# GpSimd begins the rope of the context when VectorE has written the second half's normalised rows of the first layer norm

### Which function is being tuned?

```
x = x + tanh(g_xattn[0]) * L0_xattn(layernorm(x), ctx)
x = x + tanh(g_ffn[0])   * L0_ffn(layernorm(x))          # 8 experts, top 2
x = x + tanh(g_xattn[1]) * L1_xattn(layernorm(x), ctx)
x = x + tanh(g_ffn[1])   * L1_ffn(layernorm(x))          # 16 experts, top 2, and a shared one
```

```
q_big  = rope(einsum('bshk,hkq->bshq', (hidden @ Wq.T), w_kc_q))     # 192 channels a head
kv_r   = rope(kv_c)                                                  # the rope of the context
scores = einsum(q_big @ W_qr, kv_r @ W_kr);  attn = softmax(scores)
ctx_c  = attn @ kv_r;  out = (ctx_c @ w_kc_kv) @ Wo.T
```

### What does the change do?

GpSimd gets one more wait ahead of the first operation of `rope_context`: for the semaphore of the normalised tiles that VectorE writes, at 4. `ln[0].before` is 0; VectorE raises this semaphore by 2 in the first half and by 2 in the second. Nothing is removed.

```
                 hd = DC // 2
                 pool.wait_ge(context_cols_loaded, 16 * 4)
+
+                pool.wait_ge(ln[0].xn, ln[0].before + 4)
                 step(kvT_s, kvT_s, for_batches(cosT_s[:], NB), ALU.mult)
                 step(kvTrot_s, kvTrot_s, for_batches(sinT_s[:], NB), ALU.mult)
                 pool.wait_ge(context_step, 2)
```

### What does the profiler show before the change?

The page is one execution under the profiler, slowest core; times in us unless marked ns, Lnnn a source line. Parts: engine busy times, 40 slices in busy tenths (PEclk is TensorE's granted clock), DMA queues, the critical chain, the costliest instruction groups (busy, mean ns, idle before and its releaser), DMA issues.

```text
span 534.4 us, 9206 instructions
## 1 busy us (share of the span) xinstructions
PE 471.6 (88%) x3230; PEld 391.1 (73%) x3230; DVE 390.0 (73%) x830; ACT 196.2 (37%) x375; POOL 176.6 (33%) x153
## 2 busy tenths in 40 slices
PE   4499999999999999999999899999999887999700
PEld 4377668667666799888889788887799776888600
DVE  6997899889889766689678757768846785655423
ACT  2233322233142531334332356654823510555400
POOL 4825011101104000455550024441352537653064
PEclk9889999999999999999999999999899987999955
DMA  8302202201310300001100533412311403558244
GB/s 275 111 1 78 80 1 78 78 5 73 137 61 17 135 2 1 0 20 41 59 2 1 201 111 118 145 33 90 118 60 32 159 0 75 144 153 127 97 127 129
DMA packets 20287, 42.43 MB, mean 79 GB/s; under 512 B 3392, under 2 KB 10816, under 8 KB 20256
## 3 DMA queue, kind: packets, MB, share of 16 engines
q1 hardware_dynamic: 18000, 35.85, 20.0%
q0 software_dynamic: 2256, 6.16, 5.4%
HBM read 35.85 MB, written 6.16 MB: 79 GB/s over the span
## 4 chain that ended last, share of the span: by engine, by line
PE 65%; DVE 15%; issue 10%; POOL 7%; DMA 2%; ACT 1%; POOLq 0%; SPq 0%; DVEq 0%; ACTq 0%
PE ps L583 12%; PE ps L584 11%; PE ps L585 11%; PE ps L735 8%; PE ps L631 3%; POOL fg L566 2%; PE ps L683 2%; POOL probs L440 2%; PE ps L996 2%; PE ps L591 2%; PE ps L1016 1%; POOL experts_split L462 1%; PE ps L641 1%; PE ps L1017 1%; PE ps L604 1%
## 5 line engine op out<-in xcount | busy, mean ns | idle before, releaser
L440 POOL TENSOR_TENSOR probs<-probs,rowrec 128x512 f32<-128x512 f32 x28 | 28.6, 1044 | 160.4 <-DVE rowrec L1546 160.2
L1100 ACT ACTIVATE PT_hi<-ps 128x512 fp32r<-128x512 f32 (+1 forms) x64 | 34.9, 604 | 53.6 <-PE ps L641 52.6
L583 PE MATMUL ps<-xs_hi,A_hi 128*128 128x512 f32 x128 | 52.5, 410 | 1.5 <-DVE xs_lo L1499 1.5
L584 PE MATMUL ps<-xs_lo,A_hi 128*128 128x512 f32 x128 | 50.4, 394 | 0.0
L585 PE MATMUL ps<-xs_hi,A_lo 128*128 128x512 f32 x128 | 50.2, 392 | 0.0
L1508 DVE TENSOR_TENSOR PT_lo<-ps,PT_hi 128x512 fp32r<-128x512 f32 (+1 forms) x64 | 40.4, 683 | 6.0 <-ACT PT_hi L1100 5.5
L462 POOL TENSOR_TENSOR experts_split<-experts_raw,experts_split 128x768 fp32r<-128x768 f32 (+1 forms) x16 | 29.3, 1844 | 29.0 <-ACT experts_split L1100 29.0
L583 PE MATMUL ps<-N_hi,PT_hi 128*128 128x256 f32 x128 | 36.4, 284 | 0.0
L558 POOL DMA_INDIRECT xg<-xn_rows,idx x31 | 29.5, 951 | 20.8 <-PE ps L996 10.0
L584 PE MATMUL ps<-N_lo,PT_hi 128*128 128x256 f32 x128 | 36.1, 282 | 0.0
L585 PE MATMUL ps<-N_hi,PT_lo 128*128 128x256 f32 x128 | 35.9, 281 | 0.0
(11 more groups left out here) (223 smaller groups left out, 1333.2 us busy)
## 6 DMA issues: line engine op xcount, KB each, us to landing
W<-attn SPq DMA_DIRECT2D x8, 704.0 KB, 4.2
W<-attn SPq DMA_DIRECT2D x8, 672.0 KB, 4.4
W<-attn SPq DMA_DIRECT2D x16, 320.0 KB, 4.4
y_rows<-yout SPq DMA_DIRECT2D x15, 256.0 KB, 3.1
WF<-ffn SPq DMA_DIRECT2D x8, 384.0 KB, 4.3
experts_raw<-ffn SPq DMA_DIRECT2D x2, 1536.0 KB, 7.1
experts_raw<-ffn SPq DMA_DIRECT2D x2, 1152.0 KB, 5.9
X<-x SPq DMA_DIRECT2D x4, 256.0 KB, 5.1
```

Source lines behind the costliest of these rows:

```text
L440: nc.gpsimd.tensor_tensor(part, part, rowrec[:, 4 * h:4 * h + 4, :].unsqueeze(3).to_broadcast([P, 4, 2, L]), ALU.mult).then_inc(s.p, 1)
L583: nc.tensor.matmul(dst, lhs[0], rhs[0], start=start, stop=False)
L584: nc.tensor.matmul(dst, lhs[0], rhs[1], start=False, stop=False)
L1100: return nc.scalar.activation(dst, src, ACT.Copy)
```

### What were the times without the change?

| | |
|---|---|
| median of 3 runs | 537.19 us (536.71 to 537.55) |
| profiled execution | 536.2 us, its span 534.4 us |
| PE busy | 471.6 us, 88% |
| DVE busy | 390.0 us, 73% |
| ACT busy | 196.2 us, 37% |
| POOL busy | 176.6 us, 33% |

### Did it help?

New time over old: 0.9871, so faster.

The changed kernel takes 530.26 us (median of 4 runs, 527.98 to 531.18) against 536.95 (4 runs, 535.86 to 537.55): ratio 0.9871, 95% interval 0.9836 to 0.9907. The profiled execution took 531.18 us, its span 529.3. Two later sets of runs of the same kernel gave 0.9845 (0.9788 to 0.9903) and 0.9874 (0.9817 to 0.9931). The forecast was 529.0.

The account below looks back on a forecast made before the run. TensorE, busy 88% of the span, was taken as the bound, with a 6.83 us hole behind VectorE. Its 9.8 us gain less 1.6 given back to GpSimd's late end made 8.2: 537.19-8.2 = 529.0 us, range 527.2 to 531.0.

Parts of the forecast that it names:

- (a): Second half of layer norm: without GpSimd's interference VectorE writes the normalised rows at 17.66 instead of 26.63, 9.0 us earlier.
- (b): TensorE in the opening: the 6.83 us hole and its half clock vanish, so it reaches the scores 9.8 us earlier.
- (c): GpSimd's moved rope ends at 33.0 and holds ScalarE's `G` copy; 1.6 us given back, scores 8.2 us earlier.
- (d): Behind the scores the chain repeats in the same order, so 8.2 us goes through to the end.
- the allowance for this: Bounds of the forecast: 0.5 us to either side for the medians, which spread 0.84 over three runs.
- PSUM operations held up too: Rival: VectorE's ropes also wait beside GpSimd's long operations; only 1.8 us saved, 535.4 us; chance 3%.
- the rule of the Trainium skill: VectorE and GpSimd lock a shared port pair, VectorE's own pair never waits; with it 8.2 us saved, without 1.8.
- The clock in the new gap: Rival: TensorE's clock falls in the 1.6 us gap before the scores, losing 1.8 us; 530.8 us; chance 5%.
- GpSimd not late: Rival: GpSimd doesn't hold the copies or works faster alone, so TensorE's 9.8 us count; 527.4 us; chance 5%.
- part given back in the loop: Rival: `vbd_lo` comes 3 us later against TensorE in the loop, losing 3 us; 532 us; chance 4%.
- VectorE's slowness not GpSimd's doing: Rival: layer-norm rows still come at 26.63 and GpSimd's rope ends at 42.0; 0.8 us slower, 538.0; chance 2%.
- the wait met already: Rival: GpSimd's new wait is satisfied by a count from the first half; nothing changes, 537.2 us; chance 1%.

Follow-up runs that it names:

- the later start: Changed kernel, but GpSimd's rope waits for the second half's last `xs_lo` instead of the normalised rows: 534.41 us, ratio 0.9940.
- the memsets: Kernel before the change, three column operations of GpSimd's rope replaced by eight memsets, rope of the keys left out: 524.8 us, one run.
- the start at `shift`: Changed kernel, but GpSimd waits for VectorE's `shift`, one step before the two normalised rows: 528.38 us, one run.
- own scratch: Changed kernel with GpSimd's rope scratch in the empty transposed-probabilities tile instead of `G`, ScalarE's whole-rope wait moved to `vbd_hi`: 528.56 and 526.36 us.
- both edits: Changed kernel with rope scratch in a tile of its own and GpSimd waiting for the second half's last `xs_lo`: 531.96 us, one run.

### Why was the prediction right?

**(a) VectorE's chain:** both rows expected at 17.66, measured 17.12, 17.36 and 17.25, and 16.27 with the later start; the beginning of the chain moves by half a microsecond either way from one execution to another with the arrival of `x` and of the first weights. From L1488 to the rows' end it is 2.40 us, where 2.52 was counted. The cause is shown by every profile with the wait, the sort of conflict by the memsets and by the start at `shift`, one run each.

**(b) TensorE:** the hole and the half clock are gone; the score queries end at 32.47 where 32.1 was expected. The sum let the second half's products wait for VectorE's `xs_lo` (21.3, and measured 21.30), and left out TensorE's own bridge of fillers, 0.67 us in the chain: TensorE reached these products at 21.71 and was itself the last one.

**(c) What is late next:** GpSimd's end sets the first copy into `G`; 33.0 expected, 32.45 measured (32.7 in the repeat). The gap ahead of the scores, 1.6 expected, is 0.8 to 1.4. The scores start 8.66 us earlier, 8.2 expected, and end 8.5 earlier. The repeats, own scratch and later start show it.

**(d) Through to the end:** the 8.5 us are whole at the last transposes, at 367.5 and 367.7 in two of the three profiles (8.8 and 8.6 there; 0.3 us more than at the first transposes, which took 1.28 us before, partly waiting for GpSimd, and take 1.03 now). In the third, at 369.2, 7.1 are left. For the rest, "nothing later hangs on a fixed hour" was right for the waits and overlooked TensorE's clock, whose half-rate stretches differ from execution to execution: by 1.7 us near 178, and by most of the 5.3 us (156.7 to 162.0) in the last third. For single runs this is nearly as large as the gain. The term that was mis-sized is the allowance for this, 0.5 us to either side: the medians of the three sets lie 5.1 to 8.7 us under before's. The opening was right for its reasons; that the first set's 530.26 also lies within 527.2 to 531.0 is in part luck, since the third set's 531.10 lies just outside.

**Rivals.** PSUM operations held up too: falls, 0.68 us beside 2.4 us operations. That agrees with the rule of the Trainium skill (SBUF — State Buffer, "SBUF: two separate sides") that was weighed: by the runs here the operations with two SBUF inputs were held beside reading operations and not beside memsets, the one-input row operations beside both, and those with an input in PSUM beside neither. The clock in the new gap: it held over 0.8 to 1.4 us, and fell after 4.9 us (later start) and 2.8 us (both edits). GpSimd not late, part given back in the loop: neither; the second does happen once GpSimd starts 3.4 us later (20.76). VectorE's slowness not GpSimd's doing, and the wait met already: both fall with 0.16 us and the start at 17.27.

### What carries over to other kernels?

When a chain of tiny VectorE operations shows durations of microseconds, look at what GpSimd does in the same moments: if the ends coincide with its instructions, move its work behind the chain, not beside it. Count first how long the moved work is and who waits for its end; here it had 0 us to spare, and the reuse of one tile as scratch (`G`) cost another 1.5 to 1.8 us at the next transposes. A gain of some microseconds is read at a milestone close to the change, and then followed from milestone to milestone, before a difference in the total is explained.

### What did the runs show that I had not expected?

- The granted clock in the 32 us behind the last transposes is 1.00, 0.95 or 0.89 in mean for the same instructions, and single runs of one kernel lie up to 7.9 us apart (533.55 to 541.47 for the kernel before).
- A filler, an fp32 product of 128x128 by 128x128, stands as two matmuls in the trace and takes 0.22 us at the granted clock 1.00 (116 in 13.11 us).
- VectorE's two row operations were held by memsets (1.45 against 0.73 us), while its operations with two SBUF inputs beside the same memsets ran at 0.16.
